# Weighing from PSUM in two layers of a graph network: one-hots and exponentials kept in PSUM instead of SBUF

**Profile.** One profiled execution on the slowest core, in us unless ns is written; L12 is line 12 of the kernel. 1 busy time (PEld: TensorE's weight loads), 2 busy tenths in 40 slices (PEclk: granted clock), 3 DMA queues, 4 the chain that ended last, 5 costly groups with the idle time before them and its releaser, 6 DMA issues.

```text
span 4606.9 us, 56735 instructions
## 1 busy us (share of the span) xinstructions
PE 2984.7 (65%) x17142; PEld 2481.6 (54%) x17142; DVE 2451.4 (53%) x5100; ACT 974.7 (21%) x2136; POOL 3290.3 (71%) x3338
## 2 busy tenths in 40 slices
PE   4544444545887888887368888888835554555553
PEld 3444444444776777776257777777634443344443
DVE  7555555555666666665555555555573323333248
ACT  0100000004323333232112222222241111111125
POOL 7777777775777777776777777777617777777751
PEclk7555555558999999898689999999965555555567
DMA  4151111124777777775266666666422211212211
GB/s 106 51 168 51 51 51 51 51 54 128 188 188 194 193 190 189 190 191 134 69 164 154 154 157 158 157 155 157 120 72 52 53 52 52 53 52 53 53 55 58
DMA packets 600630, 514.44 MB, mean 112 GB/s; under 512 B 99790, under 2 KB 532093, under 8 KB 600334
## 3 DMA queue, kind: packets, MB, share of 16 engines
q0 software_dynamic: 105472, 216.60, 18.8%
q10 hardware_dynamic: 210704, 154.61, 12.5%
q1 hardware_dynamic: 284158, 139.62, 11.2%
HBM read 410.93 MB, written 91.26 MB: 109 GB/s over the span
## 4 chain that ended last, share of the span: by engine, by line
POOL 51%; issue 17%; DVE 4%; PE 2%; DMA 2%; ACT 1%; DVEq 1%; POOLq 0%; ACTq 0%
POOL g L546 24%; POOL nodes L546 16%; POOL work L546 8%; PE bank L646 2%; POOL b_by_rank L592 1%; POOL xr_by_rank L592 1%; DVE bst L1415 1%; POOL acc L582 1%; DMA nodes<-a_src,srct 0%; DVE work L1887 0%; DVE z_mix L1881 0%; PE bank L651 0%; DVE z_mix L1876 0%; DVEq L1875 0%; DVE mv L1418 0%
## 5 line engine op out<-in xcount | busy, mean ns | idle before, releaser
L1371 DVE TENSOR_TENSOR acc<-bank,acc 128x512 f32 x588 | 407.1, 692 | 1126.7 <-PE bank L646 1060.3
L646 PEld LDWEIGHTS bank<-quads,work 128*128 128x128 f32 x3920 | 603.2, 230 | 326.3 <-issue 320.6
L646 PE MATMUL bank<-quads,work 128*128 128x128 f32 x3920 | 641.2, 318 | 195.6 <-DMA work<-x,srct 195.6
L646 PE MATMUL bank<-quads,g 128*128 128x128 f32 x1568 | 395.3, 432 | 554.9 <-DMA g<-x,srct 324.5
L646 PEld LDWEIGHTS bank<-quads,g 128*128 128x128 f32 x1568 | 343.5, 323 | 603.1 <-issue 578.3
L989 ACT COPY bank<-zeros 128x384 f32<-128x384 f32 x588 | 283.2, 482 | 1774.2 <-DVE acc L1371 1732.7
L546 POOL DMA_INDIRECT g<-x,srct x392 | 379.0, 967 | 173.1 <-issue 119.2
L546 POOL DMA_INDIRECT g<-in_x,srct x392 | 393.5, 1004 | 125.5 <-issue 118.9
L546 POOL DMA_INDIRECT nodes<-in_x,srct x390 | 389.9, 1000 | 118.8 <-issue 118.5
L546 POOL DMA_INDIRECT nodes<-xl,srct x390 | 389.6, 999 | 118.9 <-issue 118.6
L546 POOL DMA_INDIRECT g<-xl,srct x392 | 387.2, 988 | 119.5 <-issue 119.2
(11 more groups left out here) (328 smaller groups left out, 5567.2 us busy)
## 6 DMA issues: line engine op xcount, KB each, us to landing
partial<-acc ACTq DMA_DIRECT2D x196, 288.0 KB
work<-local_rank ACTq DMA_DIRECT2D x392, 128.0 KB
work<-xr_by_rank SPq DMA_DIRECT2D x784, 64.0 KB
work<-b_by_rank SPq DMA_DIRECT2D x784, 64.0 KB
work<-in_rel_t ACTq DMA_DIRECT2D x196, 128.0 KB
g<-acc SPq DMA_DIRECT2D x126, 64.0 KB
g<-in_x,srct POOLq DMA_INDIRECT x392
scan_penalties<-work SPq DMA_DIRECT2D x14, 448.0 KB, 7.0
```

The source lines that it names most:

```text
L646: return nc.tensor.matmul(to, lhsT, rhs, start=start, stop=stop, skip_group_check=True)
L1371: v.tensor_tensor(window, partial_bank(l, q)[:, :], window, ALU.add).then_inc(partial_copied, 1)
```

**Old kernel.**

| what | value |
| --- | --- |
| median of 3 runs without a profile | 4600.01 us (4598.38 to 4610.4) |
| the profiled execution's own time | 4608.67 us |
| its span, first to last instruction | 4606.9 us |
| POOL busy | 3290.3 us (71% of the span) |
| PE busy | 2984.7 us (65%), with PE weight loads 2481.6 us beside it |
| DVE busy | 2451.4 us (53%) |
| ACT busy | 974.7 us (21%) |
| instructions | 56735 |

**Task.**

```
x = layernorm(x + L0(x));  x = layernorm(x + L1(x));  x = layernorm(x + L2(x));  x = layernorm(x + L3(x))

L0:  segment_sum(edge_weight[:, None] * x[src], dst)

L1:  h = layernorm(x);  xl = h @ W_l + b_l;  xr = h @ W_r + b_r        # 8 heads of 16 channels
     e = xl[src] + xr[dst];  e = where(e > 0, e, 0.15 * e)
     alpha = einsum(e, att)                                            # per edge and head
     ex = exp(alpha - segment_max(alpha, dst)[dst])
     out = segment_sum(xl[src] * ex / segment_sum(ex, dst)[dst], dst)
     x + relu(out + bias)
```

**Patch.**

- First layer: the comparison writes its one-hots to PSUM bank 1 instead of `onehot`, and the weighing reads them there and writes to `onehot`. For quads 1 to 5, which follow each other without an `accumulate` between them, the comparison waits for the weighing of the quad before. A small matmul of `tables_on_pe` and the addition that reads it move from bank 1 to bank 2.
- Second layer: the exponentials replace their arguments in bank 2. The first instruction of `weigh` takes both halves of bank 2, 64 columns, times the fields WEIGHT and FIRST of `rec`, so that `msg` gets its exponentials from there; the field WEIGHT is set to 1.0 once, ahead of the sweep. The second instruction reads the exponentials from bank 2.

```diff
-                    mm(bank[1][0:3, 0:2 * D], lnb3[:], w_lr[:]).then_inc(prep_pe, 1)
+                    mm(bank[2][0:3, 0:2 * D], lnb3[:], w_lr[:]).then_inc(prep_pe, 1)
...
-                nc.scalar.activation(msg[:, r, :, D:D + HEADS], bank[2][:, 0:TQ * HEADS].rearrange("p (t h) -> p t h", h=HEADS),
-                                     ACT.Exp).then_inc(ex_ready, 1)
+                weights = bank[2][:, 0:TQ * HEADS]
+                nc.scalar.activation(weights, weights, ACT.Exp).then_inc(ex_ready, 1)
...
                 dve.wait_ge(partial_done, FILLS + i + 1 - ONEHOT_RING[0])
-                v.tensor_tensor(onehot[:, to], *every_tile(P, i, LRANK), ALU.is_equal).then_inc(slots_equal, 1)
+                equal = bank[1][:, :].rearrange("p (t e) -> p t e", e=P)
+                if 1 <= i <= ONEHOT_LEAD:
+                    dve.wait_ge(onehot_ready, i)
+                v.tensor_tensor(equal, *every_tile(P, i, LRANK), ALU.is_equal).then_inc(slots_equal, 1)
                 dve.wait_ge(slots_equal, i + 1)
-                v.tensor_tensor(onehot[:, to], onehot[:, to], of_tiles(rec, P, i, WEIGHT), ALU.mult).then_inc(onehot_ready, 1)
+                v.tensor_tensor(onehot[:, to], equal, of_tiles(rec, P, i, WEIGHT), ALU.mult).then_inc(onehot_ready, 1)
...
-                    v.tensor_tensor(b_lr, b_lr, bank[1][0:3, 0:2 * D], ALU.add)
+                    v.tensor_tensor(b_lr, b_lr, bank[2][0:3, 0:2 * D], ALU.add)
...
             v.tensor_copy(lrow, lrow_i)
+            v.memset(rec[:, :, WEIGHT], 1.0)
             v.memset(penc, -BIG)
...
-                top = bank[2][:, TQ * HEADS:2 * TQ * HEADS]
                 dve.wait_ge(ex_ready, i + 3)
-                v.tensor_tensor(msg[:, r, :, D + HEADS:], top.rearrange("p (t h) -> p t h", h=HEADS),
-                                of_tiles(rec, HEADS, i, FIRST), ALU.mult)
-                exr = msg[:, r, :, D:D + HEADS]
+                v.tensor_tensor(msg[:, r, :, D:].rearrange("p t (k h) -> p t k h", k=2),
+                                bank[2][:, 0:2 * TQ * HEADS].rearrange("p (k t h) -> p t k h", k=2, h=HEADS),
+                                rec[:, i * TQ:(i + 1) * TQ, WEIGHT:FIRST + 1].unsqueeze(3).broadcast_to([P, TQ, 2, HEADS]),
+                                ALU.mult)
+                exr = bank[2][:, 0:TQ * HEADS].rearrange("p (t h) -> p t h", h=HEADS)
                 v.tensor_tensor(msg[:, r, :, 0:D].rearrange("p t (h c) -> p t h c", c=HC),
                                 quad_rows(1, q).rearrange("p t (h c) -> p t h c", c=HC),
                                 exr.unsqueeze(3).broadcast_to([P, TQ, HEADS, HC]), ALU.mult).then_inc(weighted, 1)
```

More of the change, by code:

```diff
@@ L77 @@
 SUMS_RING = 6
+ONEHOT_LEAD = 5
 PE_QUADS, DVE_QUADS, SP_QUADS = 4, 7, 4
@@ L1548, in tables @@
                     dve.sem_inc(hist_dve, 1)
-            sweep([(accumulate(0), 0), (weighted_ranks, 5), (hist_one_hots, HIST_LEAD)], tables)
+            sweep([(accumulate(0), 0), (weighted_ranks, ONEHOT_LEAD), (hist_one_hots, HIST_LEAD)], tables)
             dve.wait_ge(x_in, 16)
@@ L1867, in _ @@
             dve.wait_ge(state_kept, NBAT)
-            sweep([(accumulate(3), 0), (equal_slots(3), 5)], own_gate)
+            sweep([(accumulate(3), 0), (equal_slots(3), ONEHOT_LEAD)], own_gate)
             parts = "p b (k f) -> p (b k) f"
```

**Forecast.** POOL, issuing one gather after another, was taken as the bound. Savings of 43.1 us in the first layer and 18.4 in the second, 61.5 together, taken from the median 4600.01, gave 4538.5 us; range 4515 to 4563.

**After the run.** Faster: a run takes 1.3% less time than it did.

The changed kernel takes **4545.81 us** (median of 4 executions, 4544.45 to 4546.98) against 4601.86 us for the kernel before on the same chip (4598.38 to 4610.4): ratio 0.9873, 95% interval 0.9861 to 0.9885. The forecast was 4538.5 within 4515 to 4563. The profiled execution took 4544.45 us, its span 4542.7, 64.2 less than before.

What follows compares the result with a forecast made beforehand.

Steps and rivals of the forecast that it cites:

- POOL is the bound: All layers: POOL issues gathers back to back; DVE, ACT or PE changes count only if they change a gather's length.
- First layer, -43.1: First layer's weighing: with one input in PSUM, all holds of gathers under it go, saving 43.1 us.
- Second layer, -18.4: Second layer's feature weighing: with exponentials read from PSUM, its holds of gathers go, saving 18.4 us.
- Terms costed at nothing: Both layers: changed durations of compare, weighings, exponentials and widened 64-column instruction are covered by idle time or waits, 0 us.
- The sum against the median: Whole kernel: the 61.5 us saving was taken from the median of before, 8.7 us below the profiled execution.
- Rival 1: Second layer: the transposed compare locks to a bad phase and takes back the gain, +20 us, 4557; chance 0.15.
- Rival 2: Both layers: holds come from something the weighings keep, such as SBUF output; no gain, 4600; chance 0.05.
- Rival 3: Second layer: PE drops to its low clock and becomes the bound, +151 us there, 4708; chance 0.03.
- Rival 4: Second layer: the transposed compare's starts fall into quiet places, all its 20.2 us go too, 4518; chance 0.05.

Runs made afterwards that it cites:

- experiment 9: Changed kernel with 150 extra compares in the first layer, one input and the output in PSUM; 4543.43 us.
- experiment 1: Changed kernel with the first layer's one-hots back in SBUF, the second layer's change kept; 4586.1 us.
- the second profile: Changed kernel run again without any edit, for a second profile and more rounds; 4549.28 us.
- experiment 3: Changed kernel, but the first layer's weighing reads one-hot and weight from SBUF and writes to PSUM, where nothing reads it; 4586.32 us.
- experiment 6: Changed kernel, but the second layer's feature weighing takes the exponentials from their copy in SBUF; 4558.05 us.
- experiment 4: Kernel before, with the small histogram compare put ahead of the first layer's compare and weighing, no operand moved; 4569.16 us.
- experiment 7: Changed kernel with the transposed compare of the second and third layers as a two-input instruction, its second input in PSUM; 4521.01 us.
- experiment 5: Changed kernel with the first layer's compare reading its row of 0 to 127 from SBUF, so two SBUF inputs; 4554.08 us.

**Why the prediction was right.**

- *POOL is the bound, and only a gather's length counts.* Right: in every version POOL's waits on other engines during the gathers stayed at a few us in all, and experiment 9 added 103 us of DVE for nothing.
- *First layer, -43.1.* Measured -42.4 between the two profiles; 36 to 40 by the medians of experiment 1.
- *Second layer, -18.4.* The holds under L1662 went to none. The layer gained 22.6, because L1412's holds came out at 15.0 instead of 20.2. Over the ten profiles in which that compare has its fast form its holds lie between 13.2 and 20.2 us, so this is chance of phase, inside the ends that were given (0 and 41). By medians the part is smaller, 7 to 12 us, and that difference is not explained.
- *Terms costed at nothing.* The compare +8 ns where -9 to +9 stood; L1663 +32 where +33 stood; the feature weighing 678 where 683 was kept; Exp -15. The weighing of the first layer stayed at 692, the upper of its two ends. The covering waits grew no shorter than the stages did.
- *The sum against the median.* This is where 4538.5 and 4545.8 part. The sum was right against the profiled execution (61.5 forecast, 64.2 measured in span). Taking it from the median of before assumed that an execution 8.7 us faster than the profiled one has the same holds. The medians moved by 56.0. Executions of the kernel before ranged from 4596 to 4618 over all chips used, those of the changed one from 4544.45 to 4551.7. Where the faster executions of before save their time was not seen, since that kernel was profiled once.
- *Rival 1 (the compare takes it back)* fell, 20.2 to 15.0, or to 18.2 in the second profile. *Rival 2 (no gain: output side or position)* fell by experiments 3 and 6. With it falls, for these indirect DMAs, the inference in the Trainium skill, "SBUF — State Buffer", Who interferes with whom, that descriptor generation needs only the write interface, so that a tensor_tensor does not stall it: 149 gathers were held by an instruction that wrote nothing to SBUF. Whether it is the generation of descriptors that is held or the reading of the indices, no run tells apart. The same section's rule on two SBUF inputs agrees with the runs here: 43.1 us of holds in the first layer before, 43.3 in experiment 3, none by the weighing in the changed kernel. *Rival 3 (PE clock)* fell: 0.92 to 0.95. *Rival 4* was met in part, 5 of its 20 us.
- *Two readings that were too neat.* "No other wait of a group comes to more than 0.3 us" is true of the rows shown; the groups left out have 1.5 and 2.1 us behind PE in the third layer and 53.9 us in the fourth, where it waits once for `x`. Nothing hangs on it, since the change leaves these layers alone. And rival 3 took its factor of 1.39 from matmuls of 128 and of 144 columns; with 128 columns in both, 432 and 296 ns, it is 1.46, which would have made that rival dearer. The clock did not fall, so it was not put to the test.

What the prediction lacked: it named the phase as what decides L1408's holds, and did not draw the same conclusion for L1388, whose 43 us were a matter of where it stood (experiment 4).

**What to carry to other kernels.**

Where POOL issues indirect DMAs back to back, look at the spread of their durations before anything else, and lay the long ones over DVE's timeline: an instruction with two SBUF inputs, or a one-input one in its fast form, can lengthen a gather that starts or runs under it. Put one operand in PSUM, even if the DVE instruction gets slower by it (experiment 7: 0.18 us longer each, 25 us gained), or move the instruction by a few tenths of a us within the loop (experiment 4: 37 us without touching an operand). Price such holds by the phase of each instruction against the gathers, not by its length and count.

**What the runs showed of the hardware.**

- A DVE instruction with two SBUF inputs lengthens a gather if it began about 0.05 us or more before the gather and still runs 0.12 us after the gather's start. The hold is the instruction's end less that moment. Of 786 gathers in seven kernels that started 0.03 us or more into such an instruction, and for which this gives a hold of over 0.02 us, 777 fit it to 0.025 us. The other nine started within 0.05 us of the instruction's start and were not held.
- Begun behind the gather's own start, the same instruction costs nothing, even if it runs through the point 0.12 us after it: in the seven kernels it began 0.03 to 0.12 us behind a gather 56 times, and none of these gathers took over 0.95. So the 0.12 is a constant of the rule for the hold; it is not shown to be the moment at which the gather reads. About 100 times in the first layer of the kernel before L1388 began 0.3 to 0.95 us into a gather, and none of these took over 0.95 either.
- The other way round, the DVE instruction can be the one that waits: in those nine cases it took 0.75 to 0.77 us instead of about 0.69, as in the second pair of experiment 5. In all 89 cases in which it began between 0.045 us before and 0.03 us behind a gather that was not held, it ended 0.72 to 0.73 us after the gather's start, however early it had begun. Which of the two comes first is settled within some hundredths of a us around the gather's start.
- The one-input compare in its fast form (L1408, 0.49 us) also holds a gather that is well under way: 67 of its 100 holds in the second layer of the changed kernel are of this kind, 10.2 of 15.0 us. Its holds are of three sorts, by when in the gather it begins: its end less 0.12, less 0.44 or less 0.82 us after the gather's start. Of 653 gathers of the second layer held beside this compare alone, in six kernels, 609 fit one of these to 0.015 us.
- An operand in PSUM instead of SBUF made a two-input DVE instruction of 512 columns neither slower nor faster to speak of (681 to 693 ns for the compares and weighings of the first layer, 671 with a bf16 input), and one whose elements are read 16 times over took 678. ACT's exponential over 32 columns was 15 ns shorter with its output in PSUM.
